# First attention's query rows fetched inside the projection block

### What is the reference?

```python
def _layernorm(x, axis=-1, eps=1e-05):
    m = jnp.mean(x, axis=axis, keepdims=True)
    v = jnp.var(x, axis=axis, keepdims=True)
    return (x - m) / jnp.sqrt(v + eps)

...
    def _L0_xattn_ref(query, key_value, Wq, bq, Wk, bk, Wv, bv, Wo, bo):
        ...
        B, SQ, SKV, E, H = (4, 512, 512, 256, 16)
        HD = E // H

        def stablemax(x):
            s = jnp.where(x >= 0, x + 1.0, 1.0 / (1.0 - x))
            return s / jnp.sum(s, axis=-1, keepdims=True)
        b = query.shape[0]
        q = query @ Wq.T + bq
        k = key_value @ Wk.T + bk
        v = key_value @ Wv.T + bv
        q = q.reshape(b, -1, H, HD).transpose(0, 2, 1, 3)
        ...
        scores = jnp.einsum('bhqd,bhkd->bhqk', q, k) / np.sqrt(HD).astype(np.float32)
        attn = stablemax(scores)
        context = jnp.einsum('bhqk,bhkd->bhqd', attn, v)
        context = context.transpose(0, 2, 1, 3).reshape(b, -1, E)
        return context @ Wo.T + bo
...
    x = x + _L0_xattn_ref(_layernorm(x, axis=-1), ctx_1024, ...)
    x = x + _L0_ffn_ref(...)
    x = x + _L1_xattn_ref(...)
    x = x + _L1_ffn_ref(...)
```

### What does the change do?

The loads of chunk 0's first two groups of query rows, and of its float32 rows, move from the start of `attention0` into SyncE's stream of `project`, after the stores of chunks 0 and 1. They wait for chunk 0's stores only. The buffers that they fill lie at the end of the arena now, so that nothing of `project` shares them. SyncE no longer waits for the last stores at the end of `project`; later loads of each chunk, and VectorE before it first writes a buffer that may lie over the staging buffers, wait for the stores. The wait for the placed keys moves to TensorE.

```diff
--- before.py
+++ after.py
@@ -294,6 +294,22 @@
                ("T", 2), ("N", 3), ("Q", 2), ("T", 3), ("Q", 3))
 
 
+NN, NE = 3, 5
+Q0_AT = 41600 - HG * QC - DC * QC
+
+
+def load_linear(sp, b, c, m):
+    sp.dma_start(b.q32_0[:, m, :], b.q32[m * P:(m + 1) * P, c * QC:(c + 1) * QC]).then_inc(b.loaded32[m], 16)
+
+
+def load_first(sp, b, c, g):
+
+    for r in range(NB):
+        sp.dma_start(b.q0[r:ROW_MASK:NB, (g % 2) * HG:(g % 2 + 1) * HG, :],
+                     b.qd[0][QPART[r], g * HG * HD:(g + 1) * HG * HD, c * QC:(c + 1) * QC]
+                     .rearrange("(h d) q -> d h q", d=HD)).then_inc(b.loaded0[g % 2], 16)
+
+
 def project(nc, b, io):
 
 
@@ -308,14 +324,20 @@
     rest = b.carve([P, SK])
     parts = [b.carve([P, 3, SKP], bf16) for _ in range(DC)]
     xn = [b.carve([P, TC, D]) for _ in range(2)]
-    qf = b.carve([P, DC, QC])
-    qrest = b.carve([P, DC, QC])
-    qparts = b.carve([P, 3, DC, QC], bf16)
     ktok = b.carve([P, KT, D])
     ctx_sum = b.carve([P, DC])
     own = b.carve([P, H // DC])
     bk_row = b.carve([P, D])
     vsum = b.carve([1, HROW])
+    assert b.used >= b.attn_at + (NN + NE) * HG * QC
+    qf = b.carve([P, DC, QC])
+    qrest = b.carve([P, DC, QC])
+    qparts = b.carve([P, 3, DC, QC], bf16)
+    assert b.used <= Q0_AT
+    b.q0 = b.carve([P, 2 * HG, QC], bf16, at=Q0_AT)
+    b.q32_0 = b.carve([P, DC, QC])
+    b.loaded0 = [b.sem(f"a0_loaded{g}") for g in range(2)]
+    b.loaded32 = [b.sem(f"a0_loaded32_{m}") for m in range(DC)]
     n = "p0_"
     s = norm_sems(b, n)
     k_made, k_out, v_made, v_out, v_zero, pads, made = (b.sem(n + x) for x in (
@@ -324,7 +346,7 @@
     k_less = [b.sem(f"{n}k_less{r}") for r in range(2)]
     k_stored = [[b.sem(f"{n}k_stored{m}_{r}") for r in range(3)] for m in range(DC)]
     b.placed = [b.sem(f"{n}placed{m}") for m in range(DC)]
-    turned, copied, q_made, q_out, q_stored = (b.sem(n + x) for x in (
+    turned, copied, q_made, q_out, b.q_stored = (b.sem(n + x) for x in (
         "turned", "copied", "q_made", "q_out", "q_stored"))
     q_part = [b.sem(f"{n}q_part{r}") for r in range(3)]
     q_less = [b.sem(f"{n}q_less{r}") for r in range(2)]
@@ -374,13 +396,15 @@
             for c in range(NCH):
                 sp.wait_ge(q_out, DC * (c + 1))
                 sp.dma_start(b.q32[:, c * QC:(c + 1) * QC].rearrange("(m p) q -> p m q", p=P), qf
-                             ).then_inc(q_stored, 16)
+                             ).then_inc(b.q_stored, 16)
                 for r in range(3):
                     sp.wait_ge(q_part[r], DC * (c + 1))
                     sp.dma_start(b.qd[0][r, :, c * QC:(c + 1) * QC].rearrange("(m p) q -> p m q", p=P),
-                                 qparts[:, r]).then_inc(q_stored, 16)
-            sp.wait_ge(b.placed[0], 16 * NB)
-            sp.wait_ge(q_stored, 16 * NST * NCH)
+                                 qparts[:, r]).then_inc(b.q_stored, 16)
+                if c < 2:
+                    sp.wait_ge(b.q_stored, 16 * NST)
+                    load_first(sp, b, 0, c)
+                    load_linear(sp, b, 0, c)
 
         @block.tensor
         def _(pe):
@@ -533,7 +557,7 @@
             def queries(c):
 
                 if c >= 1:
-                    act.wait_ge(q_stored, 16 * NST * c)
+                    act.wait_ge(b.q_stored, 16 * NST * c)
                 for r in range(3):
                     for m in range(DC):
                         act.wait_ge((q_out, *q_less)[r], DC * c + m + 1)
@@ -602,7 +626,7 @@
                     if c >= 1:
                         dve.wait_ge(q_part[0], at - DC + 1)
                         dve.wait_ge(q_less[0], at - DC + 1)
-                        dve.wait_ge(q_stored, 16 * NST * c)
+                        dve.wait_ge(b.q_stored, 16 * NST * c)
                     if at == 0:
                         dve.wait_ge(wq_in, 32)
                     dve.tensor_scalar(qf[:, m, :], b.bank[6 + m][:, :], b.bq[:, 0, m:m + 1],
@@ -752,19 +776,17 @@
 
 
     b.used = b.attn_at
-    q = b.carve([P, 2 * HG, QC], bf16)
-    q32 = b.carve([P, DC, QC])
-    NN, NE = 3, 5
+    q, q32 = b.q0, b.q32_0
     pring = b.carve([P, NN * HG, QC])
     ering = b.carve([P, NE * HG, QC])
     accs = b.carve([P, G, QC])
     n = "a0_"
     scored, clipped, exped, valued_p, valued_e, squared_pool, squared_act = (b.sem(n + x) for x in (
         "scored", "clipped", "exped", "valued_p", "valued_e", "squared_pool", "squared_act"))
-    loaded = [b.sem(f"{n}loaded{g}") for g in range(2)]
-    loaded32 = [b.sem(f"{n}loaded32_{m}") for m in range(DC)]
+    loaded, loaded32 = b.loaded0, b.loaded32
     f = finish_sems(b, n)
     fin = Finish(b, 0, f, accs)
+    assert b.used <= Q0_AT
     NV = G * KT
     PG = U // 2
     NS = 2
@@ -821,21 +843,6 @@
                 wide = (E * CAP + P) // P * ROW
                 return [flat[:, at:min(at + DC * QC, wide)] for flat in flats for at in range(0, wide, DC * QC)]
 
-            def load32(c, m):
-                sp.dma_start(q32[:, m, :], b.q32[m * P:(m + 1) * P, c * QC:(c + 1) * QC]
-                             ).then_inc(loaded32[m], 16)
-
-            def load(c, g):
-
-                for r in range(NB):
-                    sp.dma_start(q[r:ROW_MASK:NB, (g % 2) * HG:(g % 2 + 1) * HG, :],
-                                 b.qd[0][QPART[r], g * HG * HD:(g + 1) * HG * HD, c * QC:(c + 1) * QC]
-                                 .rearrange("(h d) q -> d h q", d=HD)).then_inc(loaded[g % 2], 16)
-
-            load(0, 0)
-            load32(0, 0)
-            load(0, 1)
-            load32(0, 1)
             later = load_later(sp, b, io)
             pieces = clearings()
             sp.wait_ge(zero, 1)
@@ -844,11 +851,13 @@
                     if c * G + g >= 2:
 
                         sp.wait_ge(scored, (c * G + g - 1) * PG)
-                        load(c, g)
+                        if g == 0:
+                            sp.wait_ge(b.q_stored, 64 * (c + 1))
+                        load_first(sp, b, c, g)
                     if c >= 1 and g % 2 == 0:
 
                         sp.wait_ge(valued_p, (c - 1) * NV + (g + 2) * KT)
-                        load32(c, g // 2)
+                        load_linear(sp, b, c, g // 2)
                     at = c * G + g
                     for piece in pieces[len(pieces) * at // (NCH * G):len(pieces) * (at + 1) // (NCH * G)]:
                         sp.dma_start(piece, zeros[:, 0:piece.shape[1]]).then_inc(b.cleared, 16)
@@ -898,6 +907,8 @@
 
             for c in range(NCH):
                 for i in range(PC2):
+                    if c == 0 and i == 0:
+                        pe.wait_ge(b.placed[0], 16 * NB)
                     if c == 0 and i == 2 * PG:
 
                         pe.wait_ge(b.placed[1], 16 * NB)
@@ -933,6 +944,8 @@
             def sums_out(c, g):
 
                 dve.wait_ge(valued_e, c * NV + (g + 1) * KT)
+                if c == 0 and g == 0:
+                    dve.wait_ge(b.q_stored, 64 * NCH)
                 dve.tensor_scalar(accs[:, g % G, :], ACC[g % 2], b.less[:, g % G:g % G + 1], None, ALU.add
                                   ).then_inc(f.acc_out, 1)
```

### Where does the old version spend its time?

How to read it: one execution, slowest core, us unless ns; L and a number is a source line. 1 busy time by engine, 2 the same in 40 slices (tenths; PEclk the granted TensorE clock), 3 DMA queues, 4 the chain that set the end, 5 groups by cost and what they waited for, 6 DMA issues and landing times. The chain is left out here.

```text
span 2192.0 us, 34438 instructions
## 1 busy us (share of the span) xinstructions
PE 2013.3 (92%) x12728; PEld 1038.4 (47%) x12728; DVE 1327.0 (61%) x2176; ACT 1204.9 (55%) x1686; POOL 655.2 (30%) x338
## 2 busy tenths in 40 slices
PE   7799999999999669999689999999999977899993
PEld 5322232322322459999413333333333226799993
DVE  6488888888888522222497887887887625211114
ACT  3499989889889211111316766776776750333331
POOL 2466666666666211111402002001000006322121
PEclk9899999999999679999869999999999996999997
DMA  8512112121120566665440000000000017666663
GB/s 254 175 75 97 47 62 91 46 97 51 53 95 1 184 239 222 218 218 176 126 107 14 21 12 6 26 16 1 30 15 1 1 24 256 206 177 188 176 188 109
DMA packets 112594, 224.65 MB, mean 102 GB/s; under 512 B 15246, under 2 KB 77582, under 8 KB 106414
## 3 DMA queue, kind: packets, MB, share of 16 engines
q1 hardware_dynamic: 95118, 198.94, 27.0%
q0 software_dynamic: 12528, 18.93, 4.4%
q10 hardware_dynamic: 4784, 4.59, 0.7%
HBM read 153.56 MB, written 68.34 MB: 101 GB/s over the span
## 5 line engine op out<-in xcount | busy, mean ns | idle before, releaser
L1551 ACT ACTIVATE arena<-psum 128x512 f32<-128x512 f32 x832 | 434.8, 602 | 238.0 <-PE psum L1343 237.5
L947 DVE TENSOR_SCALAR arena<-psum 128x1024 f32<-128x1024 f32 x416 | 492.8, 1220 | 118.6 <-PE psum L911 118.6
L1375 DVE TENSOR_REDUCE arena<-psum 128x1 f32<-128x802 f32 (+1 forms) x512 | 481.6, 986 | 102.2 <-PE psum L1272 99.9
L814 POOL TENSOR_TENSOR arena<-arena 128x2048 f32<-128x2048 f32 x112 | 402.7, 3601 | 229.2 <-DVE arena L947 229.2
L863 PE MATMUL psum<-arena 128*32 128x512 f32 x3328 | 400.8, 598 | 2.7 <-ACT arena L978 2.5
L978 ACT ACTIVATE arena<-arena 128x2048 f32<-128x2048 f32 x208 | 383.7, 1896 | 1.0 <-POOL arena L814 1.0
L2045 PE MATMUL psum<-arena 128*128 128x128 f32 x2720 | 317.6, 277 | 3.4 <-DVE arena L2134 3.4
L2045 PEld LDWEIGHTS psum<-arena 128*128 128x128 f32 x2720 | 316.7, 194 | 7.6 <-issue 4.6
L1272 PE MATMUL psum<-arena 99*128 99x512 bf16 (+2 forms) x1024 | 272.8, 349 | 17.5 <-DVE arena L1375 15.9
L1343 PE MATMUL psum<-arena 102*128 102x512 bf16 x832 | 268.5, 386 | 4.7 <-ACT arena L1551 3.5
L911 PE MATMUL psum<-arena 96*128 96x512 bf16 x832 | 225.2, 385 | 11.0 <-DMA arena<-q_parts 9.9
(11 more groups left out here) (210 smaller groups left out, 1200.2 us busy)
## 6 DMA issues: line engine op xcount, KB each, us to landing
arena<-in_w SPq DMA_DIRECT2D x55, 1024.0 KB, 5.3
arena<-in_w SPq DMA_DIRECT2D x23, 2048.0 KB, 7.7
sorted_in<-xnT SPq DMA_DIRECT2D x64, 512.0 KB, 5.0
arena<-q_parts SPq DMA_DIRECT2D x192, 64.0 KB, 2.2
arena<-sorted_in SPq DMA_DIRECT2D x62, 129.0 KB, 2.1
arena<-k_parts SPq DMA_DIRECT2D x18, 416.0 KB, 7.8
k_parts<-arena SPq DMA_DIRECT2D x12, 416.0 KB, 3.2
q_parts<-arena SPq DMA_DIRECT2D x15, 256.0 KB, 3.0
```

The source lines that it names most:

```text
L814: pool.tensor_tensor(unit(ering, place(c, v, NE)), p, p, ALU.mult).then_inc(squared_pool, 1)
L947: dve.tensor_scalar(unit(pring, place(c, v, NN))[:, 2 * QC * (i % 2):2 * QC * (i % 2 + 1)], pair(i), 1.0, 1.0, ALU.add, ALU.max).then_inc( ...
L1375: dve.tensor_reduce(mx2[:, m // 2, m % 2:m % 2 + 1], slot[k][:, 0:hi - lo], AX.X, ALU.max).then_inc(mread, 1)
L1551: act.activation(ring[:, i % NW, :], b.bank[i % NS1][:, :], ACT.Exp).then_inc(exped, 1)
```

### What were the times without the change?

| what | value |
|---|---|
| time, median of 3 runs | 2200.84 us (2195.23 to 2201.65) |
| profiled execution: time, span | 2194.92 us, 2192.0 us |
| TensorE matmuls busy | 2013.3 us (92% of the span) |
| VectorE busy | 1327.0 us (61%) |
| ScalarE busy | 1204.9 us (55%) |
| GpSimd busy | 655.2 us (30%) |
| mean granted TensorE clock | 0.945 |
| six loads of query parts, first attention | 64.0 KB each |

### Faster or slower?

About level: a run takes 0.31% less time than it did.

The changed kernel took 2191.17 us (median of 6 runs, 2189.13 to 2192.78) against 2198.4 us for the kernel before (6 runs, 2195.23 to 2201.65). The medians differ by 7.2 us. The ratio of the runs is 0.9969, with a 95% interval of 0.9959 to 0.998: faster by 0.31%, clear of noise. The profiled execution took 2191.2 us, with a span of 2188.4 us, where the one before had 2194.92 and 2192.0 us.

A forecast was written before the change was run, and what follows sets the result against it. The prediction took the hand-over from projection to first attention to be bound by a chain of DMAs while nothing computes. 7.2 us there and 1 us of clock were summed to 8 us off 2200.8: 2192.8 us, range 2187 to 2198.5.

The forecast's parts named there:

- The chain at the hand-over: Between projection and first attention: the 1.8 us store wait and 5.5 us of row loads leave the path, 7.2 us gained.
- The start at 85.0 us: At the start of the first attention: the first score matmul could start at about 85.0 us instead of 92.22 us.
- the issue of the last stores stays where it was: At the projection's end: SyncE still issues the last query stores until 84.5 us, and the barrier stays, some 0.4 us.
- A higher clock, 1 us: Around the start of the scores: a gap under 3 us may keep TensorE's clock up, counted as 1 us gained.
- The added loads are hidden: In the projection: SyncE's wait for chunk 0's stores and seven loads, some 4.4 us to 57 us, are early and hidden.
- The fear that the score matmuls start slowly after the barrier: At the first scores: a slow start adds 5 us; with 3 us of delayed chunk 1 stores, 8 us are lost.
- The sum: Over the whole kernel: 8 us off 2200.8 us, so 2192.8 us.

### Why was the prediction right in its size and wrong in two of its terms?

**The chain at the hand-over: right, and the main cause of the gain.** The prediction took 1.8 us of waiting for the last stores and 5.5 us of loads off the path, and 7.2 us in sum. The stretch from the end of the last store's issue to the first score matmul fell from 7.70 to 0.59 us, by 7.1 us. Its two parts were measured alone: with the wait for the stores put back, the stretch was 2.36 us and the kernel took 2193.0 us, 1.8 us more; with the loads put back into the attention block and the wait left out, it was 5.98 us and the kernel took 2196.2 us, 5.0 us more. So about 5.4 us of the 7.1 come from the early loads and 1.8 us from the dropped wait. Against the kernel before, run beside them, these two kernels gained 4.9 us and 1.8 us; the last is not clear of noise.

**The start at 85.0 us: wrong.** The forecast had the first score matmul at 85.0 us. It started at 87.71 us, and at 88.14 us in a second trace. The term that failed is that the issue of the last stores stays where it was, at 84.5 us. It ended at 87.12 us. The prediction read the change as moves of loads and waits, and overlooked that it also moves the three query staging buffers to another place in the arena. There GpSimd's 128x512 subtraction takes 1.170 us instead of 1.092, ScalarE and TensorE, which depend on it, start later, TensorE's clock falls at another moment, and the projection from its first to its last query store takes 45.9 us instead of 43.4. It is not the early loads: with the loads late again it was 45.9 us too. It is the place: the kernel before with nothing but these buffers moved by one word had the subtraction at 1.169 us, the same 45.9 us, and took 2200.9 us, 2.9 us longer; the changed kernel with the buffers 23 words further (at the fast place) had 1.089 us and 43.4 us, and its scores started at 85.92 and 85.41 us, near the 85.0 that was forecast. The 2.5 us divide so, by the intervals between the query stores: with the wait for the last stores put back, TensorE kept its full clock until chunk 3, and the second chunk after the first store was only 0.3 us later than before (28.19 against 27.89 us); the next interval, in which the clock fell, was 2.0 us longer (12.56 against 10.55 us). In the changed kernel the clock fell at chunk 1, and the 2.0 us are in the interval up to chunk 2. About 2.0 us thus come with the clock's fall at a chunk's query matmuls and 0.5 us without it; only one trace has the fall at another chunk, so this split is less sure than the sum. The fall itself goes with the slow subtraction in all six such traces and with the fast one in one of five, where it cost 0.7 us.

**A higher clock, 1 us: wrong.** TensorE idled 3.0 us instead of 9.9 us, and the clock fell all the same, to 0.50 of full rate from 90 to 92.2 us, with a mean of 0.75 from there to 100 us. Before, it was 0.55 from 92.2 to 100 us. From the first score matmul to the first routing maximum it took 653.9 us before (92.22 to 746.16) and 654.3 us after (87.71 to 742.01), so nothing was gained there; this term is 0. The second trace of the changed kernel has 654.3 us too, and two more of the kernel before 654.0 and 653.6 us; in the variants it was 651.8 to 655.4 us. The low spell came later instead of going away. Before, the clock was down already in the gap, stayed at 0.50 until 98 us and was 0.68 from 98 to 100 us; after, it was 0.81 from 88 to 90 us, 0.50 from 90 to 96 us and 0.98 from 96 to 98 us. Worked out from these rows, about 7.1 us of the scores ran at the low clock before and about 6.8 us after. The Trainium skill, in TensorE: Matmul & The Clock Gate, under "What's actually happening", has the clock at either of two levels, 1.2 or 2.4 GHz. By that rule the trace agrees: 0.50 and 1.00 are the levels seen in stretches where it doesn't change, and 0.75 is a mean over a change.

**The added loads are hidden: right.** The forecast priced seven loads behind chunk 0's stores. They held SyncE until 56.9 us, as forecast, and chunk 1's first store went out at 56.95 us instead of 54.11. Its last part was not ready until later. Seven more follow chunk 1's stores, from 60.1 to 64.7 us, long before chunk 2's first store at 71.08 us; the forecast left them out, and they cost nothing. The projection without any of these loads was no shorter, and with them and the fast place of the buffers it took the same 43.4 us as before. The fear that the score matmuls start slowly after the barrier did not come true: 0.59 us from the last issue.

**The sum.** Forecast were 8 us, measured 7.2 us, and 2191.2 us lies in the range given. The forecast of 2192.8 us counted from 2200.8 us, the median of three runs; six runs have 2198.4. Counted from there, 8 us would have given 2190.4 us, 0.8 us below the measured time instead of 1.6 us above it. By the traces the account is 7.1 us won and 2.5 us lost, which is 4.6. The other 2 to 3 us of the measured 7.2 are not located. The spans of three traced executions of the kernel before (2192.0, 2194.8 and 2195.3 us) and two of the changed one (2188.4 and 2188.8 us) differ by 5.4 us in the mean, and the part behind the start of the scores, in which the code is nearly the same, varies from 2099.8 to 2102.6 us between executions of the kernel before alone. That the total came out so near is therefore partly luck: an overlooked loss of 2.5 us in the traces is not seen in full in the medians. What the place of the buffers costs the changed kernel's typical execution stays open: with the fast place its medians were 2190.7 and 2188.5 us, without it 2191.2 and 2191.9 us. Over all runs the means are 2190.1 us (11 runs) and 2191.1 us (12 runs), and these sets were not run side by side.

### What carries over to other kernels?

At a block's end, read what stands between the last issue of a store and the first matmul that needs it. If the rows first needed were stored long before, as chunk 0's were here, load them in the block before, and leave only later readers to wait for the later stores; here this was worth 7.1 us of a 7.7 us stretch. When a change lays out buffers anew, compare the duration of every operation on a moved buffer before and after: a single word cost 7% of an operation on the path. A cost or gain of 2 us in 2200 can be plain in a trace and yet not be resolved by 5 or 6 timed runs.

### What was not expected of the hardware?

GpSimd's 128x512 subtraction of a bf16 from a float32 operand depends on where its buffers start: the median is 1.088 to 1.092 us with `qf` at word 30778 or 34682 of the arena, 1.169 us at 30779, 1.162 to 1.170 us at 34659 and 1.156 us at 34660. An even word is thus not enough. The second layer's key projection has twelve operations of the same form, on buffers that start at words 21430, 23926, 26422 and 37286 by the sizes in the code, and in both kernels they take 1.09 us. All the places with 1.09 us leave a remainder of 2 when divided by 4 words (16 bytes), the three others 3, 3 and 0. Divided by 8 words the places with 1.09 us leave 2 and 6. So one good place in every 16 bytes fits all that was seen, while one in every 8, 32 or 64 bytes does not. No run was made for this, and the remainder 1 was not seen. VectorE's write of `qf` took 0.745 us in the stretch from 35 to 60 us at words 30778, 34659 and 30779 alike. The Trainium skill, in SBUF — State Buffer, under "Specifications (TRN2)", states lines of 16 bytes there and a penalty for each cross to a new one. The runs agree with it in the length of 16 bytes; that crossed lines are what costs the time, none of them shows.

The moment at which TensorE's clock falls in the projection differs between executions and kernels: at chunk 1 (5.40 us for eight query matmuls instead of 3.70) after a gap of 2.09 us, but not at chunk 1 after a gap of 2.10 us in the kernel with the wait for the last stores put back (3.70 us), where it fell at chunk 3 after a gap of 2.31 us instead.
